# A 5x5 depthwise convolution moved out of a mixing stage, into band matrices over image rows

### What is the reference?

```python
N, C, H, W, D = (2, 64, 256, 256, 2)
for i in range(D):
    x = x + _conv(x, pos_w[i], pos_b[i], 1, groups=x.shape[1])       # 3x3 per channel
    y = x.transpose(0, 2, 3, 1)
    y = y + _attn(_ln(y, ln1_g[i], ln1_b[i]), ...)
    y = y + _glu(_ln(y, ln2_g[i], ln2_b[i]), ...)
    x = y.transpose(0, 3, 1, 2)

def _attn(y, ...):
    q, kimg, vimg = jnp.split(y @ qkv_w + qkv_b, 3, -1)
    ...                                              # softmax over selected windows -> out
    lepe = _conv(vimg.transpose(0, 3, 1, 2), lepe_w, lepe_b, 2, groups=c).transpose(0, 2, 3, 1)  # 5x5 per channel
    return (out + lepe) @ wo_w + wo_b

def _glu(y, ...):
    xh, vh = jnp.split(y @ fc1_w + fc1_b, 2, -1)
    xh = _conv(_conv(xh, pw_w, None, 0), dw_w, dw_b, 1, groups=dw_w.shape[0])   # 1x1, then 3x3 per channel
    return (gelu(xh) * vh) @ fc2_w + fc2_b
```

### What does the change do?

- The 5x5 convolution becomes a stage of its own, `lepe`. Positional also forms the values (one product with the value matrix per unit) and stores them as V. `lepe` puts 64 row pairs of both parities on the partitions and, for one channel, both images on the columns; a banded 128x128 matrix per channel and horizontal tap, made on the host and loaded from HBM, does the five vertical taps. The rows at the seam of the two blocks are done by smaller bands. The scaled sums of attention are added there; the result is stored as Y.
- Mixing is one product on Y, the residual, and the norm in the form that positional already had (variance and its root on narrow tiles, spread by transposes).
- Glu goes by quads: 512 columns per product instead of 256.
- The input image is laid out in row pairs on the host, so the copy of it at the start is gone, and the loop over layers is unrolled. The preparation of the old convolution matrices is gone.

```diff
+def row_pairs(x):
+
+    pairs = x.reshape(N, C, RP, 2, W).transpose(0, 3, 1, 2, 4).reshape(N, P, RP, W)
+    return np.ascontiguousarray(np.pad(pairs, ((0, 0), (0, 0), (1, 1), (0, 0))))
...
-                xv = I["x"].rearrange("n c (r p) w -> n p c r w", p=2)
-                for n in range(N):
-                    for p in range(2):
-                        sp.dma_start(IMG[0, n, 64 * p:64 * p + 64, 1:RP + 1, :], xv[n, p]).then_inc(s_init, 16)
-                        k += 1
...
-    with nc.Fori(0, D) as d:
+    for d in range(D):
...
+        lepe(nc, I, d, sbt, pst, clear, S, allsems, V, AO, RR, Y)
+        mixing(nc, sbt, pst, clear, c, S, allsems, wod, attb, Y, X1, X2, XH2)
...
 def positional(...):
+                    sp.wait_ge(S["v_ready"], past(last(s, n), 2, 1))
+                    sp.dma_start(V[n, :, bass.ds(s * SRP, SRP), :], vo[:, n, :, :]).then_inc(S[f"v_stored{n}"], 16)
...
+                    if at(2):
+                        _, n2, k2, q2 = at(2)
+                        for h in range(2):
+                            pe.wait_ge(S["plus_ready"], past(q2, 2, h))
+                            pe.wait_ge(S["factor_ready"], past(q2, 2, h))
+                            nc.tensor.matmul(pf[:, h, :], wv[:, :], rows(xh, n2, 2 * k2 + h), start=True, stop=True
+                                             ).then_inc(S["v_done"], 1)
...
+                        for h in range(2):
+                            act.wait_ge(S["v_done"], past(q2, 2, h))
+                            nc.scalar.copy(rows(vo, n2, 2 * k2 + h), as_rows(pf[:, h, :])).then_inc(S["v_ready"], 1)
...
+HALVES, HCH, BLOCKS = 2, 4, 2
+BROWS = RP // BLOCKS
+MIDQ = 4
+IN_BUFS, BANKS = 3, 6
...
+def lepe(nc, I, d, sbt, pst, clear, S, allsems, V, AO, RR, Y):
+
+    STEPS_L = HEADS * HALVES * BLOCKS
+    CHANNELS = STEPS_L * HCH
...
+            @block.sync
+            def _(sp):
+                def load(i):
+                    g, half, b, pair = place(i)
+                    span = slice(BROWS * b, BROWS * b + BROWS)
+                    if b == 0:
+                        if pair >= 2:
+                            sp.wait_ge(S["row_conv"], HCH * BLOCKS * (pair - 1))
+                        sp.dma_start(band[:, pair % 2, :, :, :].rearrange("p c x m -> p (c x m)"), I["bands"][d, pair]
+                                     ).then_inc(S[f"band_loaded{pair % 2}"], 16)
+                    if i >= IN_BUFS:
+                        sp.wait_ge(S["row_conv"], HCH * (i - IN_BUFS + 1))
+                    for h in range(2):
+                        for n in range(N):
+                            ch = 64 * h + 8 * g + HCH * half
+                            sp.dma_start(vt[64 * h:64 * h + 64, i % IN_BUFS, :, n, 2:2 + W],
+                                         V[n, ch:ch + HCH, span, :].rearrange("c r w -> r c w")
+                                         ).then_inc(S[f"v_loaded{i % IN_BUFS}"], 16)
...
+                    if i >= IN_BUFS:
+                        sp.wait_ge(S[f"row_stored{i % IN_BUFS}"], 64 * (i // IN_BUFS))
+                    for h in range(2):
+                        for n in range(N):
+                            ch = 16 * g + HCH * half
+                            sp.dma_start(at[64 * h:64 * h + 64, i % IN_BUFS, :, n, :],
+                                         AO[n, h, ch:ch + HCH, span, :].rearrange("c r w -> r c w")
+                                         ).then_inc(S[f"a_loaded{i % IN_BUFS}"], 16)
...
+            @block.tensor
+            def _(pe):
+                def conv(t, out, matrix, source):
+                    if t >= BANKS:
+                        pe.wait_ge(S["row_ready"], t - BANKS + 1)
+                    for x in range(5):
+                        mm = nc.tensor.matmul(out, matrix(x), source(x), start=(x == 0), stop=(x == 4))
+                    mm.then_inc(S["row_conv"], 1)
...
+                    for ch in range(HCH):
+                        t = HCH * i + ch
+                        conv(t, px[:, t % BANKS, :, :], lambda x: band[:, pair % 2, ch, x, :],
+                             lambda x: vt[:, i % IN_BUFS, ch, :, x:x + W])
...
+            @block.vector
+            def _(dve):
+                for i in range(STEPS_L):
+                    g, half, b, pair = place(i)
+                    dve.wait_ge(S[f"a_loaded{i % IN_BUFS}"], 64 * (i // IN_BUFS) + 64)
+                    dve.wait_ge(S[f"r_loaded{g % 2}{b}"], 64 * (g // 2) + 64)
...
+                    nc.vector.tensor_tensor(a, a, r[:, None, :].to_broadcast([P, HCH, N * W]), ALU.mult
+                                            ).then_inc(S["row_scaled"], 1)
+                    dve.wait_ge(S["row_scaled"], i + 1)
+                    for ch in range(HCH):
+                        t = HCH * i + ch
+                        dve.wait_ge(S["row_conv"], t + 1)
+                        nc.vector.tensor_tensor(at[:, i % IN_BUFS, ch, :, :], px[:, t % BANKS, :, :], at[:, i % IN_BUFS, ch, :, :],
+                                                ALU.add).then_inc(S["row_ready"], 1)
...
+            @block.scalar
+            def _(act):
+                for i in range(STEPS_L):
+                    g, half, b, _ = place(i)
+                    act.wait_ge(S["row_ready"], HCH * i + HCH)
+                    for h in range(2):
+                        for n in range(N):
+                            ch = 64 * h + 8 * g + HCH * half
+                            act.dma_start(Y[n, ch:ch + HCH, BROWS * b + b:BROWS * b + b + BROWS - 1, :].rearrange("c r w -> r c w"),
+                                          at[64 * h + b:64 * h + b + BROWS - 1, i % IN_BUFS, :, n, :]
+                                          ).then_inc(S[f"row_stored{i % IN_BUFS}"], 16)
...
 def mixing(...):
-                    for a, pair in enumerate(terms):
-                        if a in (0, 3):
-                            nc.tensor.matmul(px[:, k % 2, a, :], (wod if a == 0 else wodn)[:, :],
-                                             attention[:, a % 2, :, :], start=True, stop=False)
-                        for q, source in pair:
-                            for g in range(3):
-                                mm = nc.tensor.matmul(px[:, k % 2, a, :], lepm[:, g, q, :], source(g),
-                                                      start=(a in (1, 2) and g == 0 and q == pair[0][0]),
-                                                      stop=(g == 2 and q == pair[-1][0]))
...
+                        nc.tensor.matmul(px[:, k % 2, :], wod[:, :], rows(y, n, k), start=True, stop=True
+                                         ).then_inc(S["points_done"], 1)
...
 def glu(...):
+                def point(n, k, px, t):
+                    above, here, below = (slice(4 * k + g, 4 * k + g + 4) for g in range(3))
+                    nc.tensor.matmul(px[:, 0, :], glum[LOWER, 0, 0, t, :], xd[LOWER, n, t, above, :], start=True, stop=False)
+                    nc.tensor.matmul(px[:, 1, :], glum[UPPER, 1, 1, t, :], xd[UPPER, n, t, below, :], start=True, stop=False)
+                    for par in range(2):
+                        mm = nc.tensor.matmul(px[:, par, :], glum[:, par, 1 - par, t, :], xd[:, n, t, here, :],
+                                              start=False, stop=True)
+                    mm.then_inc(S["points_done"], 1)
```

More of the change, by code:

```diff
@@ L127, in _ @@
                     pool.sem_inc(s, v)
-    IMG = dram("IMG", [D + 1, N, P, RP + 2, W])
+    IMG = [I["x"]] + [dram(f"IMG{i + 1}", [N, P, RP + 2, W]) for i in range(D)]
     X1 = dram("X1", [N, P, RP, W])
@@ L422, in _ @@
                 nc.scalar.copy(wkv[:, P:P + 64], wn[:, 128:192])
+                for h in range(2):
+                    nc.scalar.copy(wv[64 * h:64 * h + 64, 64 * h:64 * h + 64], wn[64 * h:64 * h + 64, 128:192])
             @place.vector
@@ L1224, in _ @@
                 in_windows(dve, 13, step)
[L1227 to L1237, removed]
-    with ExitStack() as ph:
[L1239 to L1253, removed]
-        pv = pst(ph, "ps_v", [P, 2, COLS])
+HALVES, HCH, BLOCKS = 2, 4, 2
@@ new lines, with bands @@
+BROWS = RP // BLOCKS
+MIDQ = 4
+IN_BUFS, BANKS = 3, 6
+def bands(lepe_w):
+    k = np.asarray(lepe_w).reshape(D, C, 5, 5)
+    main = np.zeros((D, HEADS * HALVES, 2, BROWS, HCH, 5, 2, BROWS), np.float32)
+    middle = np.zeros((D, 2, 4, 16, MIDQ, 5, 2, 2, 16), np.float32)
+    grouped = k.reshape(D, HEADS * HALVES, HCH, 5, 5)
+    sixteen = k.reshape(D, MIDQ, 16, 5, 5)
+    for h in range(2):
+        for ho in range(2):
+            for dy in range(5):
+                apart = dy - 2 - (h - ho)
+                if apart % 2:
+                    continue
+                for r in range(BROWS):
+                    ro = r - apart // 2
+                    if 0 <= ro < BROWS:
+                        main[:, :, h, r, :, :, ho, ro] = grouped[:, :, :, dy, :]
+                for r in range(4):
+                    ro = r - 1 - apart // 2
+                    if 0 <= ro < 2:
```

(189 more changed lines are left out.)

374 lines of the change are left out of this document (158 added, 216 removed).

### What did one profiled run look like?

How to read it: one execution, slowest core, us unless ns; L and a number is a source line. 1 busy time by engine, 2 the same in 40 slices (tenths; PEclk the granted TensorE clock), 3 DMA queues, 4 the chain that set the end, 5 groups by cost and what they waited for, 6 DMA issues and landing times. The chain is left out here.

```text
span 15065.9 us, 198791 instructions
## 1 busy us (share of the span) xinstructions
PE 13251.9 (88%) x70654; PEld 7860.9 (52%) x70654; DVE 9261.9 (61%) x11249; ACT 6445.9 (43%) x8311; POOL 4476.5 (30%) x2460
## 2 busy tenths in 40 slices
PE   3989999799989979979997999899987888778887
PEld 2544555577754535545554777654453555235552
DVE  2545555466656645445554666566527999689993
ACT  1324555211122223335553111222246888578884
POOL 1320000233322223300001333222203777157770
PEclk9989999999999989979999999999999999999999
DMA  5432222344333324422222444333231000210005
GB/s 146 137 103 75 76 76 67 108 139 134 127 103 100 94 70 135 136 61 75 72 75 86 137 132 133 114 96 100 87 132 60 22 25 22 73 41 25 22 19 178
DMA packets 888842, 1360.92 MB, mean 90 GB/s; under 512 B 80368, under 2 KB 780336, under 8 KB 790192
## 3 DMA queue, kind: packets, MB, share of 16 engines
q1 hardware_dynamic: 888496, 1356.00, 29.4%
HBM read 834.49 MB, written 554.96 MB: 92 GB/s over the span
## 5 line engine op out<-in xcount | busy, mean ns | idle before, releaser
L1197 DVE TENSOR_REDUCE a_mx<-ps_p 128x8 f32<-128x512 f32 x2048 | 1320.5, 687 | 1323.4 <-PE ps_p L1092 1323.2
L1312 PE MATMUL ps_x<-x_xd,lepm 128*128 128x256 f32 x9216 | 2119.3, 379 | 0.0
L1312 PEld LDWEIGHTS ps_x<-x_xd,lepm 128*128 128x128 f32 x9216 | 1746.0, 189 | 267.1
L1161 ACT ACTIVATE a_pr<-ps_k 128x1024 f32<-128x1024 f32 x1024 | 1049.9, 1025 | 835.0 <-PE ps_k L1111 834.9
L1353 ACT COPY x_middle<-ps_x 128x512 f32<-128x512 f32 x256 | 150.0, 586 | 2414.3 <-PE ps_x L1312 2414.3
L1092 PE MATMUL ps_p<-a_kb,a_q 64*128 64x256 f32 x8192 | 1079.7, 383 | 87.0 <-issue 69.0
L1111 PE MATMUL ps_k<-a_qm,a_kb 64*128 64x512 f32 x4096 | 1136.7, 632 | 12.5 <-ACT a_pr L1161 12.5
L1092 PEld LDWEIGHTS ps_p<-a_kb,a_q 64*128 64x128 f32 x8192 | 795.8, 190 | 639.3 <-DVE a_mx L1197 311.2
L1374 DVE SCALAR_TENSOR_TENSOR x_partial<-x_middle,attb 128x256 f32<-128x256 f32 x256 | 188.7, 737 | 1211.2 <-ACT x_middle L1353 1211.2
L534 DVE RECIPROCAL x_sd<-x_sd 128x512 f32<-128x512 f32 x256 | 856.4, 3345 | 44.3 <-ACT x_sd L542 44.3
L2379 DVE RECIPROCAL den<-den 128x512 f32<-128x512 f32 x256 | 855.0, 3340 | 3.0 <-ACT den L2306 3.0
(11 more groups left out here) (379 smaller groups left out, 28905.5 us busy)
## 6 DMA issues: line engine op xcount, KB each, us to landing
xs<-IMG SPq DMA_DIRECT2D x192, 1024.0 KB, 4.9
AO<-a_ao SPq DMA_DIRECT2D x128, 1024.0 KB, 7.0
x_xs<-XH SPq DMA_DIRECT2D x64, 1280.0 KB
g_xs<-XH SPq DMA_DIRECT2D x64, 1280.0 KB
p_xs<-IMG SPq DMA_DIRECT2D x128, 576.0 KB
X<-p_x SPq DMA_DIRECT2D x64, 1024.0 KB
XH<-p_xh SPq DMA_DIRECT2D x64, 1024.0 KB, 3.9
a_xs<-XH SPq DMA_DIRECT2D x64, 1024.0 KB, 11.0
```

Source lines behind the costliest of these rows:

```text
L1161: nc.scalar.activation(pr[:, h, pair, :, :], pk[:, :, :], ACT.Exp).then_inc(S["probs_ready"], 1)
L1197: ins = nc.vector.reduce_max(mx[:, i % 2, 2 * g:2 * g + 2, 4 * k:4 * k + 4, 8], pp[:, k, :, :].rearrange("p t (h k) -> p t h k", h=4), AX.X)
L1312: mm = nc.tensor.matmul(px[:, k % 2, a, :], lepm[:, g, q, :], source(g), start=(a in (1, 2) and g == 0 and q == pair[0][0]), stop=(g == 2 ...
```

### How fast was the old version?

| | us |
|---|---|
| median of 3 runs | 15103.97 (15077.61 to 15121.13) |
| the profiled execution | 15067.65 |
| its span | 15065.9 |
| TensorE busy | 13251.9 (88%) |
| VectorE busy | 9261.9 (61%) |
| ScalarE busy | 6445.9 (43%) |
| GpSimd busy | 4476.5 (30%) |

### What did the forecast say?

TensorE was to bound positional and the band stage, transfers the new mixing. Terms -125 - 20 + 2 x (130 + 690 - 1059 - 90) = -803 gave 14300 us, range 14000 to 14650.

### Did it help?

Faster: a run takes 10.1% less time than it did.

The changed kernel takes 13578.44 us (median of 4 runs, 13576.58 to 13590.02) against 15103.9 us before (15077.61 to 15121.13): a ratio of 0.8993, 95% interval 0.8977 to 0.9009. The span of its profiled execution is 13577.2 us against 15065.9, 1488.7 us less.

The account below looks back on a forecast made before the run.

Parts of the forecast that it names:

- transfers bind in the new mixing: New mixing: four arrays of 33.5 MB, 134 MB at 270 GB/s, take 497 us, so about 545 us a layer.
- this price, 3.1 us a unit and 400 us: New mixing on TensorE: norms at about 2.2 us a unit plus one product, 3.1 us, 128 units, 400 us.
- the old stage's fill left out of the count: Old mixing stage: taken as about 4381 - 2777 = 1604 us per layer.
- TensorE binds the band stage: Band stage: 660 products of 512 columns, 623 us a layer; with fill, middle rows and some waiting, 690 us.
- The 472 ns for a record: Product cost from positional: 483.5 / 1024 = 472 ns per 512 columns, a product being two records.
- transfers, priced at 467 us: Band stage: some 126 MB of transfers at about 270 GB/s take 467 us, less than TensorE's products.
- positional gains 130 us: Positional: two more products per quad add 1.9 us x 64 = 121 us on a full TensorE, taken as 130.
- the gated stage loses 90 us a layer: Gated stage: 256-column products at 284 ns a record become 472 per 512; 90 us off per layer.
- Less exposed waiting: Gated stage: less exposed waiting, counted with the cheaper products in the 90 us off per layer.
- the start loses 125 us and weight preparation 20: Start: the image copy, 188 us with TensorE idle, mostly goes, 125 us; weight preparation loses 20.

### Why was the prediction wrong?

14300 us was forecast, between 14000 and 14650, and 13578.4 came. The direction was right and the gain was put at about half of its size: 803 us against 1489 in the spans.

The main cause of the gain: the old mixing stage, 1631 and 1625 us in the two layers, became a band stage of 607 and 605 us and a mixing stage of 423 and 421 us, 1199 us less in all. With the gated stage and the image copy of before put back into the changed kernel, so that the convolution's move and the new mixing are left, the time is 13982.2 us against 15077.5, a ratio of 0.9276 (0.9260 to 0.9292). TensorE sets both new stages. In the old stage a third of the convolution products left out gained 174 us a layer, most of GpSimd's work left out gained 51, and both together 441. So the move gained what it did because it took away the long stream of products and GpSimd's work beside it.

The new form of the norm in mixing has a part in this that no run separates. The old one took a reciprocal of 128x512 on VectorE, 3.34 us in each unit of two row pairs; the new one takes 0.19 us on 128x8 and a copy of 0.43. A unit of the new mixing comes round every 3.05 us, so with the old reciprocal VectorE alone would have needed more than that (an estimate from these rows).

```profile
L534 DVE RECIPROCAL x_sd<-x_sd 128x512 f32<-128x512 f32 x256 | 856.4, 3345 | 44.3 <-ACT x_sd L542 44.3
```

Point by point:

- That transfers bind in the new mixing, at 270 GB/s, 545 us a layer: this step failed. The rate was scaled up from the start of the kernel before, which copies the image from HBM to HBM and moved 197 GB/s at a DMA share of 0.73. Mixing moved 343 GB/s at 0.96, and a quarter of its bytes left out changed its 423 us by nothing, while a second product on Y in each unit made it 532 us. TensorE binds it, at 3.05 us a unit. The prediction had this price, 3.1 us a unit and 400 us, and set it aside for the transfers. With the old stage's fill left out of the count (1604 us instead of 1628), this step was short by 2 x 147 = 294 us.
- That TensorE binds the band stage, 623 us of products and 690 in all: the mechanism was right, the size was not. A quarter of this stage's bytes left out gained 13 us of 606, two of the five horizontal taps left out gained about 80. The 472 ns for a record were busy time divided by the count in positional, where records run in groups of four. A group's busy time ends with its last record's latency, which the next group already overlaps, as the lines below show: a group is busy for 1.88 us, but the next one starts after 1.71, which is 0.43 us a record, as in the band stage. So the products take 1320 x 0.433 = 572 us, not 623, and fill, tail and late loads came to 34 us instead of 67: 606 us, 2 x 84 = 168 us less than forecast. That transfers, priced at 467 us, would be well clear of it was less sure than it looked: with those two taps left out the stage fell only to 530 and 521 us, and there the DMA engines were full at 251 to 258 GB/s.
- That positional gains 130 us: it gained 66 and 72, 2 x 61 = 122 us less. V's four records a quad take 1.72 us from group to group, 110 us a layer, and part of that fell into idle time: TensorE was busy for 179.4 us of a stretch of 188 before and for 188.0 after, which is 36 us over some 800.
- That the gated stage loses 90 us a layer: it lost 253 over both (layer 2 taken with the second part), 73 more than forecast. Less exposed waiting was named, but the products on half the array, which run in pairs at the same time, were left out of the sum. The streaming itself costs the same: within a group of full-array records one starts every 0.215 us for 256 columns and every 0.43 for 512. Around each two half-array pairs four steps take about 0.1 us more, in both kernels (some 0.31 and 0.52 us from start to start, as in the lines below), and the quad form has half as many such steps. An estimate: 16 of them a unit before and 8 after, 0.8 us x 128 units = 102 us of the 126 a layer.
- That the start loses 125 us and weight preparation 20: 138 and 32, 25 us more. The stretch of 188 us that was read as the copy holds the 154 us of the start and part of the weights stage.

Groups of positional's records, kernel before (start, us, instruction):

```profile
402.85 1.88 PE L663 MATMUL ps_b<-p_xd,posm 128*128 128x512 f32 x4
404.56 1.84 PE L689 MATMUL ps_v<-cst,p_sq 128*128 128x2 f32 x16
```

Half-array pairs and the full-array group behind them, gated stage, kernel before and then the changed one (one of each pair):

```profile
4802.36 0.48 PE L1450 MATMUL ps_out<-g_xd,glum 64*128 64x256 f32 x1
...
4802.68 0.38 PE L1450 MATMUL ps_out<-g_xd,glum 64*128 64x256 f32 x1
...
4802.99 1.13 PE L1455 MATMUL ps_out<-g_xd,glum 128*128 128x256 f32 x4
```

```profile
4156.87 0.69 PE L1592 MATMUL ps_b<-g_xd,glum 64*128 64x512 f32 x1
...
4157.40 0.59 PE L1592 MATMUL ps_b<-g_xd,glum 64*128 64x512 f32 x1
...
4157.93 1.98 PE L1595 MATMUL ps_b<-g_xd,glum 128*128 128x512 f32 x4
```

The 294, 168, 122, 73 and 25 us and 5 us of attention make 687 us; the gap between the forecast gain and the measured one is 686. All five terms erred to the same side.

GpSimd's work in the old stage also held VectorE. With a third of the products left out, an operation of VectorE on two SBUF tiles, 0.48 us in the median, took 4.72 us beside a GpSimd product of 4.68 us that had started 0.24 us before it, and ended 0.28 us after that. In the kernel before itself the longest of these operations took 4.76 us. The Trainium skill, "SBUF — State Buffer", section "Who interferes with whom", states that the port pair which the two engines share is an exclusive lock, and that a VectorE instruction with two SBUF inputs contends with a GpSimd instruction that reads SBUF. The trace agrees, by these 4.72 us against 0.48.

### What carries over to other kernels?

When one engine is full and a change takes its work away, look for the limit behind it before pricing the gain: leave out a part of the products, and of the second engine's work, each alone and both together. A full DMA share beside a full TensorE says nothing about which of them sets the time; leaving out some transfers does. Price a stream of products by the distance from start to start: busy time divided by the count, in short groups, counts the latency at the end of each group as well. And do not take the rate of one kind of transfer for the ceiling of another.

### What did the runs show of the hardware?

The DMA share is no measure of the rate that is left. At shares of 0.96 to 1.04 the engines moved 343 GB/s in mixing (transfers of 1024 KB, 8 KB contiguous per partition), 225 in the band stage (256 KB, rows of 1 KB) and 251 to 258 in the band stage with three of its five taps. The same band stage at 225 GB/s and a share of 0.99 was not bound by its transfers: with a quarter of its bytes left out, at 168 GB/s and 0.56, it was 13 us faster of 606. In mixing it was TensorE that set the rate: 134 MB in 128 units of 3.05 us are 344 GB/s, so no run here shows a ceiling for these transfers. The Trainium skill, "DMA: Bandwidth & Descriptors", section "Bandwidth", lists 341 GB/s for loads of 1 MB issued from GpSimd. Mixing's transfers are of that size, are issued from SyncE and go both ways, and the trace shows 343 GB/s. By this figure of the Trainium skill, an estimate, the 134 MB would take 393 us, beside the 390 us that 128 units of 3.05 us take on TensorE; it would not have told which of the two binds.
